# A graph network kernel: sums over windows of 768 rows in place of 1024, norms on ScalarE, and a later addition in a gather

### What does this kernel compute?

```python
# two layers; N = 6250 nodes of D = 256, E = 200000 edges, edge features of 128
xn = _layernorm(x)
x = x + gnn0(xn) + mix0(xn)        # then an FFN, layer 1's gnn1 + mix1, and a mixture of experts
# gnn0:
edge_proj = edge_attr @ W_sum + b_sum
sum3d = segment_sum(edge_proj, src, N)
cent_term = sigmoid(centralities @ W_cent + b_cent)
vor_term = sigmoid(voronoi_values @ W_vor + b_vor)
gnn0 = x + z_in[in_deg] + z_out[out_deg] + cent_term + vor_term + sum3d
# gnn1:
agg = segment_sum(x[src], dst, N)
out = (agg / max(deg, 1)) @ W_l.T + b_l + x @ W_r.T     # then normalized, relu
```

### Which lines change?

The windows of the first layer's sums have 768 rows in place of 1024, so 312 windows of 6 products replace 248 of 8. As 768 is no power of two, the number of windows of a block is found by a multiplication and a rounding, one operation fewer than by the shift. ScalarE computes the normed tile (scale and bias) in place of VectorE; VectorE adds x, its norm and the two sigmoid terms in two operations that combine a scaling or a shift with an addition. In layer two's gather the addition of a group stands three groups behind its one-hot in place of two.

```diff
-W1 = 1024
+W1 = 768
@@ sort_dve
-        ch.step(dve.tensor_scalar(col_i[0:NT, 0:1], col[0:NT, 0:1], float(width - 1), None, ALU.add))
-        ch.step(dve.tensor_scalar(col_i[0:NT, 1:2], col_i[0:NT, 0:1], shift, None, ALU.arith_shift_right))
-        ch.step(dve.tensor_copy(col[0:NT, 1:2], col_i[0:NT, 1:2]))
+        ch.step(dve.tensor_scalar(col[0:NT, 1:2], col[0:NT, 0:1], (width - 1) / 2, 1.0 / width, ALU.add, ALU.mult))
+        ch.step(dve.tensor_scalar(col[0:NT, 1:2], col[0:NT, 1:2], MAGIC, -MAGIC, ALU.add, ALU.add))
@@ VectorE, layer one's norms
+            ch.step(dve.tensor_tensor(shift[:], mean[:], rstd[:], ALU.mult))
+            ch.step(dve.tensor_scalar(shift[:], shift[:], -1.0, None, ALU.mult))
+            dve.tensor_scalar(grown[:], rstd[:], 1.0, None, ALU.add).then_inc(norm_ready, 1)
+            dve.wait_ge(norm_ready, 1)
             def add_terms(t, u):
-                at(dve, sg_ready, t + 1, passed["dve"])
-                for k in range(2):
-                    ch.step(dve.tensor_tensor(Rt(t), Rt(t), cv[:, (2 * u + k) * D:(2 * u + k + 1) * D], ALU.add))
-            def norm(t, u, i):
+                c = cv[:, u * 2 * D:(u + 1) * 2 * D]
+                dve.wait_ge(sg_ready, t + 1)
+                dve.wait_ge(xn_ready, t + 1)
+                ch.step(dve.scalar_tensor_tensor(out=Rt(t), in0=Rt(t), scalar=grown[:, t:t + 1], in1=c[:, 0:D], op0=ALU.mult, op1=ALU.add))
+                ch.step(dve.scalar_tensor_tensor(out=Rt(t), in0=c[:, D:2 * D], scalar=shift[:, t:t + 1], in1=Rt(t), op0=ALU.add, op1=ALU.add))
+            def terms(t, u, i):
                 if later(t):
-                    at(dve, xt_ready, t - 1, passed["dve"])
                     add_terms(t - 2, u)
-                x_u = xn[:, u * D:(u + 1) * D]
-                dve.tensor_scalar(x_u, Rt(t), mean[:, bass.ds(t, 1)], rstd[:, bass.ds(t, 1)], ALU.subtract, ALU.mult).then_inc(xn_ready, 1)
-                at(dve, xn_ready, t + 1, passed["dve"])
-                ch.step(dve.tensor_tensor(Rt(t), Rt(t), x_u, ALU.add))
@@ ScalarE
-            def store_xt(t, u, i):
-                at(act, cv_ready, t + 1, passed["act"])
+            def norm(t, u, i):
+                if t >= 2:
+                    act.wait_ge(xt_ready, t - 1)
+                act.activation(xn[:, u * D:(u + 1) * D], Rt(t), ACT.Identity, bias=shift[:, t:t + 1], scale=rstd[:, t:t + 1]).then_inc(xn_ready, 1)
+                act.wait_ge(cv_ready, t + 1)
                 act.activation(cv[:, u * 2 * D:(u + 1) * 2 * D], cv[:, u * 2 * D:(u + 1) * 2 * D], ACT.Sigmoid).then_inc(sg_ready, 1)
-                at(act, xt_ready, t + 1, passed["act"])
-                act.copy(XT[:, bass.ds(t * TS, 2 * P)], ptr[:, u, 0:2 * P]).then_inc(xt_stored, 1)
+                if t:
+                    store_xt(t - 1)
@@ VectorE, layer two's gather
-                    if g >= 2:
-                        add(g - 2, (s - 2) % 4, blocks[g - 2])
+                    if g >= 3:
+                        add(g - 3, (s - 3) % 4, blocks[g - 3])
...
-                            add_own(t, i * U + s - 1)
+                            add_own(t, i * U + s - 2)
...
-            for g in range(NW2 - 2, NW2):
+            for g in range(NW2 - 3, NW2):
                 add(g, g % 4, blocks[g])
```

More of the change, by code:

```diff
@@ L198, in sort_dve @@
         mask, cnt, tot, first, col, col_i, cum, row, win_f, ps, counted, summed = tools
-        shift = width.bit_length() - 1
         nw = tab_b.shape[1]
@@ L485, in program @@
         deg_out = sbuf(ctx, "deg_out", [P, NT])
+        grown, shift, norm_ready = sbuf(ctx, "a_grown", [P, NT]), sbuf(ctx, "a_shift", [P, NT]), sem("norm_ready")
         kmax_t = sbuf(ctx, "kmax_t", [128, NT * 2])
@@ L751, in norm @@
                 ins.then_inc(cv_ready, 1)
-            each_tile(norm)
+            each_tile(terms)
             add_terms(NT - 2, 0)
@@ L869, in _, with store_xt @@
             finish_stats_act(act)
-            def store_xt(t, u, i):
-                at(act, cv_ready, t + 1, passed["act"])
+            act.wait_ge(norm_ready, 1)
+            def store_xt(t):
+                act.wait_ge(xt_ready, t + 1)
+                act.copy(XT[:, t * TS:t * TS + 2 * P], ptr[:, t % 2, 0:2 * P]).then_inc(xt_stored, 1)
+            def norm(t, u, i):
[3 more added lines that the diff above has]
+                act.wait_ge(cv_ready, t + 1)
                 act.activation(cv[:, u * 2 * D:(u + 1) * 2 * D], cv[:, u * 2 * D:(u + 1) * 2 * D], ACT.Sigmoid).then_inc(sg_ready, 1)
-                at(act, xt_ready, t + 1, passed["act"])
-                act.copy(XT[:, bass.ds(t * TS, 2 * P)], ptr[:, u, 0:2 * P]).then_inc(xt_stored, 1)
-            each_tile(store_xt)
+                if t:
+                    store_xt(t - 1)
+            each_tile(norm)
+            store_xt(NT - 1)
             act.wait_ge(v_ones, 2)
```

### What does the profiler show before the change?

How to read it: one execution, slowest core, us unless ns; L and a number is a source line. 1 busy time by engine, 2 the same in 40 slices (tenths; PEclk the granted TensorE clock), 3 DMA queues, 4 the chain that set the end, 5 groups by cost and what they waited for, 6 DMA issues and landing times. The chain is left out here.

```text
span 6008.0 us, 56574 instructions
## 1 busy us (share of the span) xinstructions
PE 3712.1 (62%) x15558; PEld 2684.5 (45%) x15558; DVE 3375.9 (56%) x6257; ACT 777.1 (13%) x1759; POOL 3722.1 (62%) x3884
## 2 busy tenths in 40 slices
PE   0006666369200049989987776776666666646995
PEld 0002222136200049978874444444444444426885
DVE  8999999864500048884336656655333333276213
ACT  8500000123100000013230000000000000022331
POOL 1777777777877778401117777777777777601552
PEclk9999999999655579999998778877787778666997
DMA  4333333333233369840023333333333333621225
GB/s 106 98 98 105 104 101 105 101 104 105 88 102 103 105 210 333 310 157 1 1 74 104 104 104 104 105 104 105 106 106 106 106 106 106 88 70 54 73 72 168
DMA packets 577687, 661.27 MB, mean 110 GB/s; under 512 B 214094, under 2 KB 447624, under 8 KB 577186
## 3 DMA queue, kind: packets, MB, share of 16 engines
q0 software_dynamic: 145440, 364.03, 21.1%
q1 hardware_dynamic: 366046, 286.87, 16.5%
q10 hardware_dynamic: 65956, 7.55, 0.9%
HBM read 518.73 MB, written 139.39 MB: 110 GB/s over the span
## 5 line engine op out<-in xcount | busy, mean ns | idle before, releaser
L1651 POOL DMA_INDIRECT rows<-projected_rows,pw_in x1664 | 1593.3, 958 | 576.0 <-issue 485.9
L623 POOL DMA_INDIRECT rows_by_src<-ring,pos_src x1563 | 1546.4, 989 | 454.4 <-issue 432.9
L1900 PE MATMUL pg<-rows,hot 128*125 128x256 f32 x3328 | 1161.2, 486 | 647.8 <-DVE hot L1740 376.1
L1900 PEld LDWEIGHTS pg<-rows,hot 128*125 128x125 f32 x3328 | 720.5, 235 | 1063.0 <-DVE hot L1740 528.1
L1666 DVE TENSOR_TENSOR agg<-agg,pg 125x256 f32 x832 | 349.2, 420 | 1056.0 <-PE pg L1900 1050.5
L1156 PE MATMUL pw<-hot,win 128*128 128x125 f32 x3968 | 453.1, 277 | 638.4 <-DVE hot L1100 635.5
L1156 PEld LDWEIGHTS pw<-hot,win 128*128 128x128 f32 x3968 | 448.2, 193 | 643.6 <-DVE hot L1100 635.9
L1100 DVE SCALAR_TENSOR_TENSOR hot<-win,win_base,iota_f 128x1000 f32<-128x1000 f32 x248 | 340.2, 1372 | 574.1 <-DMA win<-rows_by_src 564.6
L918 PE MATMUL pqkv<-hots 128*126 128x450 bf16 x1042 | 458.4, 595 | 205.9 <-DVE hots L652 205.9
L1740 DVE SCALAR_TENSOR_TENSOR hot<-pw_in,m_block_first,g_numbers 128x250 f32<-128x250 int32 x832 | 391.1, 470 | 39.7 <-DMA m_wn<-in_L_gnn_W_r 14.8
L918 PEld LDWEIGHTS pqkv<-hots 128*126 128x126 bf16 x1042 | 193.3, 216 | 471.7 <-DVE hots L652 395.5
(11 more groups left out here) (431 smaller groups left out, 5510.7 us busy)
## 6 DMA issues: line engine op xcount, KB each, us to landing
win<-rows_by_src SPq DMA_DIRECT2D x248, 516.0 KB, 5.1
ring<-in_edge_attr SPq DMA_DIRECT2D x142, 704.0 KB, 5.2
rows<-projected_rows,pw_in POOLq DMA_INDIRECT x1664, 2.8
rows_by_src<-ring,pos_src POOLq DMA_INDIRECT x1563
XT<-moe_results SPq DMA_DIRECT2D x25, 448.0 KB
e_w<-in_L_ffn_W SPq DMA_DIRECT2D x16, 512.0 KB
pw_in<-pairs_by_dst SPq DMA_DIRECT2D x432, 2.0 KB
pw_in<-pairs_by_dst ACTq DMA_DIRECT2D x400, 2.0 KB
```

The costliest lines, as they stand in the source:

```text
L623: pool.indirect_dma_start(rows_d, bass.IndirectOffsetOnAxis(ap=pos_src[:, c:c + 1].bitcast(U32), axis=0), ring4[:, n % RINGS, c - n * HC, ...
L1651: pool.indirect_dma_start(rows[:, (2 * (s % RU) + r) * D:(2 * (s % RU) + r + 1) * D], None, proj_d, bass.IndirectOffsetOnAxis(ap=pairs_of( ...
L1900: mm = pe.matmul(pg[0:P, s % 4, 0:D], hot[:, ((s % 4) * 2 + r) * P:((s % 4) * 2 + r + 1) * P], rows[:, (2 * (s % RU) + r) * D:(2 * (s % RU ...
```

### How long did it take before?

| | |
|---|---|
| time, median of 3 | 6016.21 us (6015.06 to 6020.62) |
| profiled execution | 6009.8 us, span 6008.0 us, granted clock 0.846 |
| busy | TensorE 3712.1 us (62%), VectorE 3375.9 (56%), ScalarE 777.1 (13%), GpSimd 3722.1 (62%) |
| scatter by source | first indirect DMA at 129.9 us, last at 2163.5 us |
| sums of windows | first transfer issued at 2175.5 us, last addition at 2636.5 us |
| VectorE's one-hot, mean of one | 1372 ns at 1000 columns (windows of 1024 rows), 470 ns at 250 (layer two's) |
| norms of layer one | 1131.5 to about 1263 us |
| layer two's gather | first indirect DMA at 3129.2 us, last at 5231.7 us; last addition at 5257.5 us |

### What was expected?

The prediction took GpSimd to bound the scatter and layer two's gather, and TensorE the window sums, which alone set the end. Sum: 6016 - 18 (window sums) - 1 (norms) - 1.5 (gather) = 5995.5 us; predicted 5996 us, 5985 to 6008 us.

### Did it help?

About level: a run takes 0.47% more time than it did.

The change made the kernel slower: 6044.28 us (6040.89 to 6051.13, 8 runs) against 6016.38 us (8 runs), a ratio of 1.0047 (95% interval 1.0036 to 1.0058). The profiled execution took 6037.43 us, its span is 6035.6 us, 27.6 us more than before.

| stretch | before, us | after, us | difference |
|---|---|---|---|
| to the first transfer of the window sums | 2175.5 | 2175.7 | +0.2 |
| window sums: first transfer to last addition | 461.0 | 484.1 | +23.1 |
| projection and FFN, to layer two's first gather | 492.7 | 498.7 | +6.0 |
| layer two's gather, to its last addition | 2128.3 | 2125.9 | -2.4 |
| the rest | 750.5 | 751.2 | +0.7 |

The account below looks back on a forecast made before the run.

Parts of the forecast that it names:

- TensorE sets the pace of the window sums: Sums by source rows: TensorE is busy throughout; 1872 groups in place of 1984 take 427.5 us, 25.6 us less.
- VectorE needs 1.37 us a window: Window sums: one-hot of 1.07 to 1.11 us plus addition of 0.28 us, against TensorE's 1.37 us.
- 6 to 8 us are lost while GpSimd adds: Window sums, until 2476 us: this much of the 25.6 us gain is lost, by VectorE or smaller transfer pieces.
- smaller pieces of each transfer: Window sums: 3,096-byte transfer pieces, named beside VectorE as a possible cause of the 6 to 8 us lost.
- the way to the other side: Window sums: 64 further windows cost VectorE and DMA queues fixed amounts, stage about 475 us, kernel 6030 us; slower 0.04.
- the norms lie off the path: Scatter, bound by GpSimd: taking the norm off VectorE shortens a stretch nobody waits for, giving 1 us.
- the gather's later addition: Layer two's gather: of 24.2 us in 68 waits for TensorE, about 4 us can come back; 1 to 2 counted.

### Why was the prediction wrong?

The prediction was 5996 us (5985 to 6008), a gain of 20 us; measured were 6044.28 us, a ratio of 1.0047 (1.0036 to 1.0058). The main cause is that at the head of each loop iteration (eight windows) VectorE stands still for 1.40 us to load eight block numbers into registers, besides 0.31 us for the loop's branch; with windows of 1024 rows TensorE had enough work in hand to cover nearly all of this, with windows of 768 rows it does not, and it waits 41.7 us in 38 pieces, once an iteration. The kernel before with nothing changed but the windows of 768 rows has the same wait (41.6 us) and is 21 us slower. The proof that the pause is the cause is from two sides. With the additions three windows behind in place of two, TensorE's wait falls to 0.7 us, also in the stretch where the pause is still 1.40 us: the changed kernel went to 5977.28 us, against 6010.31 us for the kernel before on that chip. With the same loads in two lots of four the pause falls to 0.51 and 0.42 us, the wait to 1.4 us, and the kernel to 5994.94 us.

Point by point:

- Forecast: TensorE sets the pace of the window sums, and its work falls by 25.6 us to 427.5 us. The work was sized right: with the additions three windows behind TensorE was busy for 422.9 us and the stage took 428.0 us, 33.0 less than before. In the changed kernel it was busy for 437.7 us, since part of its waiting at the head of an iteration stands in its records as work (see the last section).
- Forecast: VectorE needs 1.37 us a window, as TensorE does, and 6 to 8 us are lost while GpSimd adds, by a slower VectorE or by smaller transfers. This is the step that failed. The one-hot was sized right (1.07 to 1.11 us forecast, 1081 ns measured) and so was the addition (281 ns). But the two rates were compared as if each engine ran for itself, and what happens once in eight windows was put at nothing. Let g be the first window of an iteration. VectorE adds window g-3 only when TensorE is done with it and has gone on to g-2. Then VectorE makes the one-hot of g, loads the registers, adds g-2 and makes the one-hot of g+1. So from TensorE's start on g-2 to its start on g+1 it has three windows to do, however long VectorE takes. Before: 3 x 1.79 = 5.4 us of work, while up to 5.7 us pass where GpSimd works (0.5 us to the addition of window g-3, then 5.2 us until TensorE starts on g+1, 2414.28 to 2419.52 in the trace) and 5.6 us where it is idle. After: 3 x 1.34 = 4.0 us of work, while 5.3 us pass with GpSimd idle (0.5 us, then 4.8 us, 2560.74 to 2565.56). Some 0.2 to 0.4 us an iteration were lost before, 1.3 us and more are lost now. A fourth window in hand is 5.4 us of work and covers the 5.3 us.
- The pause was visible in the trace of before: 33.8 us of idle time before VectorE's additions with no releaser, 0.6 to 1.2 us of it at the head of each of 30 iterations. I took it for slack, as it nearly was while TensorE had work. The Trainium skill, in "Runtime: NRT & Kernel Launch", § Instruction fetch mechanics, gives about 200 ns for each register in the loads from HBM that the runtime adds to a kernel. The kernel's own loads here read a table in SBUF, and at 0.22 us a register they come close to that.
- Forecast: smaller pieces of each transfer may cost time. They did not: with the additions three windows behind, the 3,096-byte pieces ran at 345 GB/s, against 337 GB/s for the 4,128-byte pieces before, both while GpSimd gathered too.
- Forecast of the way to the other side: the 64 further windows cost VectorE and the queues a fixed amount each, 1.6 us a window while GpSimd adds, the stage takes about 475 us and the kernel ends at 6030 us. The stage took 484.1 us, and the pace while GpSimd adds was 1.56 us a window. But the fixed amount comes once an iteration and not once a window, it was there before and was only uncovered, and it costs as well where GpSimd is idle (1.51 us a window, 12.1 us an iteration).
- Forecast: the norms lie off the path and give 1 us. They are off it: VectorE's part of that stage ended some 38 us sooner (its wait for the first window grew from 564.6 to 602.8 us), and the scatter's last transfer was issued at 2163.5 us in both kernels. Norms, rounding and later addition together gave 1.000 (0.999 to 1.0009), with windows of 1024 rows put back.
- Forecast: the gather's later addition gives 1 to 2 us, out of 68 waits of GpSimd for TensorE (24.2 us together). In the traces that stretch is 2.4 us shorter with all changes and 3.0 us with 1024 rows put back, and 0.5 us longer with 768 rows alone. Sign and size fit, but it is too little to be seen in the kernel's time, and the waits that should have gone did not: the changed kernel has 82 of them, 27.9 us together. That the number fits is luck as far as the runs show.
- Open: the stretch from the window sums to layer two's gather grew by 6.0 us. 4.0 us of this are in the projection of the sums (39.2 to 43.2 us for 50 tiles), whose code is the same. It is 43.3 us with 1024 rows put back and 39.1 us with 768 rows alone, so it is not the windows' size; it came with the norms or the later addition. VectorE shows 0.17 us without a releaser before every second tile there, 4.2 us in all, which is as much as the difference. What that is, and where the other 2 us come from, was not tried.

### What carries over to other kernels?

When two engines hand windows to each other, compare them over a whole loop iteration and over the windows that are in hand, not by their mean rates: a pause is free while (windows in hand) x (the slower engine's time for one) is above the whole stretch that the other engine takes to hand over the next window, its pause and its other work together (here 4.0 us of cover against 5.3 us, though the pause itself is 1.4). Shrinking the window shrinks the cover in proportion, and the pause not at all. Idle time without a releaser at a loop's head can be such a pause, even where it costs little yet. Before making tiles smaller, deepen the lead by one or spread the register loads: here that turned a loss of 0.5% into a gain of 0.6% or 0.25%.

### What did the runs show of the hardware?

- Loading numbers into registers on VectorE costs about 0.22 us each (2.40 us from a one-hot's start to the next addition with eight, 1.52 us with four), and part of it is hidden behind the operation issued before: two lots of four stood still for 0.51 and 0.42 us, one of eight for 1.40 us behind a one-hot of 1.00 us and for 1.11 us behind one of 1.29. Where VectorE had no idle time before that one-hot, eight loads stood still for 0.60 us only.
- TensorE's busy time for the same 3744 instructions was 437.7 us where it caught up with VectorE, and 422.9 us where it had a window more in hand, at the same clock. In the first case its records hold some of the waiting: where GpSimd is idle, three windows around the head of an iteration take 1.42, 1.58 and 1.41 us from start to start, the wait itself not counted, and every other one 1.34. That is 0.39 us an iteration, and 38 times that are the 14.8 us between the two figures. Busy time is no measure of work.
